# Two pairs of heads per round of an attention loop, with the 64-column products of both next to each other

### Which function is being tuned?

```python
q = (hidden_states @ Wq.T)                     # 16 heads of 128 + 64 (rotary)
ckv = hidden_states @ Wkva.T                   # 64 latent + 64 rotary
kv = _rms_norm(compressed_kv, kv_a_norm_weight) @ Wkvb.T
q_full = concat(q_nope, rope(q_pe)); k_full = concat(k_nope, rope(k_pe))
scores = einsum('bhqd,bhkd->bhqk', q_full, k_full) * SCALE
attn = softmax(where(causal, scores, min))
out = einsum('bhqk,bhkd->bhqd', attn, v) @ Wo.T
x = _layernorm(x + out)
x = _layernorm(x + (silu(x @ w_gate.T) * (x @ w_up.T)) @ w_down.T)
```

### What was edited?

A round of the loop now takes two pairs, `s` and `s+1`. TensorE does the transposes, queries and scores of both first and then `fold_b` of two pairs and `values` of two pairs in a row; `fold_turned` runs for two pairs before the loop and for the other two at the end of the first round. The transposed probabilities `pt` and the turned fold `at` are kept twice. The banks `o_bank`, `b_ps`, and `a_ps` (for the turned folds) are used in halves, one for each pair of a round, and `fold_turned` writes to `s_ps[0]`, after the maxima have been read from it. The orders of ScalarE, VectorE and GpSimd follow, and the splitting of the gate and up weights (`SPLIT_IN`) is placed by rounds of two. In the last two pairs, projections stand between the transposes, and `fold_b` and `values` come in one row. One weight load (`load_a(5)`) is issued before `load_f(0)`.

```diff
@@ -33,8 +33,7 @@
 WF = 2 * 2 * NC * P
 A_SLOTS, B_SLOTS, F_SLOTS = 4, 3, 3
 
-PROJECTED = {NP - 2: [0], NP - 1: [1, 2, 3]}
-SPLIT_IN = [[], [0], [1], [2], [3], [4], [], []]
+SPLIT_IN = {0: [0], 2: [1, 2], 4: [3, 4], 6: []}
 FIRST_POOL = 5
 TURNED = 4
 BY_TOKENS = 4
@@ -96,12 +95,12 @@
         ssq, msq, rms = (sb(n, [P, NT]) for n in ("ssq", "msq", "rms"))
         kt = sb("kt", [P, P])
         kt_hi, kt_lo = (sb(f"kt_{n}", [P, S], F32R) for n in ("hi", "lo"))
-        at = sb("at", [P, HID])
+        at = sb("at", [P, 2, HID])
         q0 = sb("q0", [P, 2, 2, P])
         q1_hi, q1_lo = (sb(f"q1_{n}", [P, 2, 2, P], F32R) for n in ("hi", "lo"))
         prob = sb("prob", [P, 2, 2, CAUSAL])
         nmax, rowsum, rrow = (sb(n, [P, 2, 2, NT]) for n in ("nmax", "rowsum", "rrow"))
-        pt = sb("pt", [P, 2, CAUSAL])
+        pt = sb("pt", [P, 2, 2, CAUSAL])
         o_hi, o_lo = (sb(f"o_{n}", [P, NP, S], F32R) for n in ("hi", "lo"))
         x_tok = sb("x_tok", [P, NT, HID])
         stats = sb("stats", [P, NT, 6])
@@ -179,14 +178,29 @@
         def q_bank(s):
             return early_q_ps if s == 1 else q_ps
 
+        def half(s):
+
+            return slice(s % 2 * S, (s % 2 + 1) * S)
+
         def o_of_ps(s):
-            return (s_ps[0] if s == NP - 2 else o_bank)[:, 0:S]
+            return s_ps[0][:, 0:S] if s == NP - 2 else o_bank[:, half(s)]
+
+        def both(s):
+
+            return s + 1 if s >= NP - 2 else s + 2 - s % 2
+
+        def b_of_ps(s):
+            return b_ps[:, half(s + 1)]
+
+        def at_of_ps(s):
+            return s_ps[0][:, half(s)]
 
         def fold_bank(s):
             return s_ps[0] if s == 1 else a_ps
 
         def fold_of_ps(s):
-            return fold_bank(s)[:, 0:NC * P].rearrange("p (c h l) -> p c h l", c=NC, h=2)
+            cols = half(s) if s >= TURNED else slice(0, NC * P)
+            return fold_bank(s)[:, cols].rearrange("p (c h l) -> p c h l", c=NC, h=2)
 
         def rope_of_raw(s):
             return wa_raw[:, s % A_SLOTS, WA_PE:WA].rearrange("p (c h d) -> p c h d", c=NC, h=2)
@@ -244,8 +258,8 @@
             load_b(0)
             load_b(1)
             load_a(4)
+            load_a(5)
             load_f(0)
-            load_a(5)
             load_b(2)
             load_a(6)
             load_f(1)
@@ -293,8 +307,9 @@
             def fold_turned(s):
 
                 pe.wait_ge(wa_loaded[s], 16)
+                pe.wait_ge(max_ready[0], 2 if s < TURNED + 2 else 4)
                 for h in range(2):
-                    last = nc.tensor.matmul(b_ps[h * LORA:(h + 1) * LORA, HID:2 * HID],
+                    last = nc.tensor.matmul(at_of_ps(s)[h * LORA:(h + 1) * LORA, :],
                                             wa_raw[:, s % A_SLOTS, WA_K + h * LORA:WA_K + (h + 1) * LORA],
                                             wa_raw[:, s % A_SLOTS, h * HID:(h + 1) * HID], start=True, stop=True)
                 last.then_inc(at_done, 1)
@@ -304,7 +319,8 @@
                 pe.wait_ge(at_ready, s - TURNED + 1)
                 pe.wait_ge(a_lo_ready, s)
                 for c in range(NC):
-                    last = nc.tensor.transpose(a_ps[:, c * P:(c + 1) * P], at[:, c * P:(c + 1) * P], ident[:, :])
+                    last = nc.tensor.transpose(a_ps[:, half(s)][:, c * P:(c + 1) * P],
+                                               at[:, s % 2, c * P:(c + 1) * P], ident[:, :])
                 last.then_inc(a_done, 1)
 
             def queries(s):
@@ -323,6 +339,8 @@
 
             def scores(s):
                 pe.wait_ge(q_lo_ready, s + 1)
+                if s in (2, 4):
+                    pe.wait_ge(at_ready, s)
                 i = s % 2
                 for h in range(2):
                     if s >= 1:
@@ -348,22 +366,22 @@
                     pe.wait_ge(pt_ready[h], s + 1)
                 if s == NP - 2:
                     pe.wait_ge(max_ready[0], NP)
-                elif s >= 1:
-                    pe.wait_ge(o_lo_ready, min(s, NP - 2))
+                elif s >= 2:
+                    pe.wait_ge(o_lo_ready, min(s - s % 2, NP - 2))
                 for k in range(NT):
                     cols = slice(0, S) if k == 0 else slice(S, CAUSAL)
                     for h in range(2):
                         last = nc.tensor.matmul(o_of_ps(s)[h * LORA:(h + 1) * LORA, k * P:S], ckv[:, k, 0:LORA],
-                                                pt[:, h, cols], start=(k == 0), stop=(k == NT - 1))
+                                                pt[:, s % 2, h, cols], start=(k == 0), stop=(k == NT - 1))
                 last.then_inc(o_done, 1)
 
             def fold_b(s):
 
                 pe.wait_ge(wb_loaded[s], 16)
                 if s >= 1:
-                    pe.wait_ge(b_lo_ready, s)
+                    pe.wait_ge(b_lo_ready, s - (s + 1) % 2)
                 for h in range(2):
-                    last = nc.tensor.matmul(b_ps[h * LORA:(h + 1) * LORA, 0:HID],
+                    last = nc.tensor.matmul(b_of_ps(s)[h * LORA:(h + 1) * LORA, :],
                                             wb_raw[:, s % B_SLOTS, h * LORA:(h + 1) * LORA],
                                             wb_raw[:, s % B_SLOTS, WB_O + h * HID:WB_O + (h + 1) * HID],
                                             start=True, stop=True)
@@ -434,24 +452,38 @@
             scores(1)
             fold_b(0)
             fold_turned(TURNED)
-
-            for s in range(NP):
+            fold_turned(TURNED + 1)
+
+            for s in range(0, NP - 2, 2):
                 transposes(s)
-                if s + TURNED < NP:
-                    turn_fold(s + TURNED)
-                if s == NP - 3:
+                if s + 4 < NP:
+                    turn_fold(s + 4)
+                queries(s + 3)
+                scores(s + 2)
+                transposes(s + 1)
+                if s + 4 < NP:
+                    turn_fold(s + 5)
+                else:
                     pe.wait_ge(q_lo_ready, NP)
                     open_sums(out_ps).then_inc(out_opened, 1)
-                if s + 2 < NP:
-                    scores(s + 2)
-                if s + 3 < NP:
-                    queries(s + 3)
-                if s + 1 < NP:
-                    fold_b(s + 1)
-                if s + TURNED + 1 < NP:
-                    fold_turned(s + TURNED + 1)
-                project(PROJECTED.get(s, []), [0])
+                scores(s + 3)
+                if s + 4 < NP:
+                    queries(s + 4)
+                if s == 0:
+                    fold_turned(TURNED + 2)
+                    fold_turned(TURNED + 3)
+                fold_b(s + 1)
+                fold_b(s + 2)
                 values(s)
+                values(s + 1)
+            transposes(NP - 2)
+            project([0, 1], [0])
+            transposes(NP - 1)
+            project([2], [0])
+            fold_b(NP - 1)
+            values(NP - 2)
+            values(NP - 1)
+            project([3], [0])
             project(range(4, NP), [0])
             project(range(NP - 1), [1])
 
@@ -558,19 +590,19 @@
 
             def pt_copy(s):
                 act.wait_ge(t_done[0], s + 1)
-                copy(pt[:, 0, :], t_ps[0][:, 0:CAUSAL]).then_inc(pt_ready[0], 1)
+                copy(pt[:, s % 2, 0, :], t_ps[0][:, 0:CAUSAL]).then_inc(pt_ready[0], 1)
 
             def o_high(s):
-                act.wait_ge(o_done, s + 1)
+                act.wait_ge(o_done, both(s))
                 copy(o_hi[:, s, :], o_of_ps(s)).then_inc(o_hi_ready, 1)
 
             def at_copy(s):
-                act.wait_ge(at_done, s - TURNED + 1)
-                copy(at[:, :], b_ps[:, HID:2 * HID]).then_inc(at_ready, 1)
+                act.wait_ge(at_done, 2 if s < TURNED + 2 else 4)
+                copy(at[:, s % 2, :], at_of_ps(s)).then_inc(at_ready, 1)
 
             def b_high(s):
-                act.wait_ge(b_done, s + 1)
-                copy(b_hi[:, s, :], b_ps[:, 0:HID]).then_inc(b_hi_ready, 1)
+                act.wait_ge(b_done, min(s + 1 + s % 2, NP))
+                copy(b_hi[:, s, :], b_of_ps(s)).then_inc(b_hi_ready, 1)
 
             def out_seed(t):
 
@@ -613,34 +645,47 @@
             q_parts(2)
             fold_hi(3)
             exps(1, 0)
-            at_copy(TURNED)
             b_high(0)
+            for s in (TURNED, TURNED + 1):
+                at_copy(s)
             pt_copy(0)
+            fold_hi(TURNED)
             exps(1, 1)
 
-            for s in range(NP):
-                if s >= 1:
+            for s in range(0, NP, 2):
+                if s >= 2:
                     pt_copy(s)
+                    if s + 4 < NP:
+                        fold_hi(s + 4)
+                    o_high(s - 2)
                     o_high(s - 1)
-                for j in SPLIT_IN[s]:
+                if s + 3 < NP:
+                    q_parts(s + 3)
+                for j in SPLIT_IN[s][:1]:
                     gate_up_high(j)
-                if s == NP - 3:
+                pt_copy(s + 1)
```

(103 more changed lines are left out.)

### Where does the old version spend its time?

The page is one execution under the profiler, slowest core; times in us unless marked ns, Lnnn a source line. Parts: engine busy times, 40 slices in busy tenths (PEclk is TensorE's granted clock), DMA queues, the critical chain, the costliest instruction groups (busy, mean ns, idle before and its releaser), DMA issues.

```text
span 82.2 us, 1742 instructions; the slowest of 8 cores (81.0 to 82.2 us)
## 1 busy us (share of the span) xinstructions
PE 75.5 (92%) x589; PEld 66.7 (81%) x589; DVE 50.5 (61%) x181; ACT 43.6 (53%) x148; POOL 40.6 (49%) x78
## 2 busy tenths in 40 slices
PE   4994999999999999999999999999999999999900
PEld 4993899996978969889797975989877899999800
DVE  3410764747838867878696996424445387993660
ACT  3201454785898796987989896310306127332000
POOL 5051698070499275191613418962089999100220
PEclk9999999999999999999999999999999999999996
DMA  0899999899972974029050700071000000000011
GB/s 0 280 185 267 307 279 324 319 340 285 259 293 21 309 242 145 0 35 372 13 155 0 263 0 0 0 211 52 0 0 0 0 0 0 0 0 4 8 64 64
DMA packets 3755, 10.47 MB, mean 127 GB/s; under 512 B 417, under 2 KB 674, under 8 KB 3746
## 3 DMA queue, kind: packets, MB, share of 16 engines
q1 hardware_dynamic: 3744, 10.36, 41.0%
q10 hardware_dynamic: 2, 0.00, 0.0%
HBM read 10.09 MB, written 0.26 MB: 126 GB/s over the span
## 4 chain that ended last, share of the span: by engine, by line
PE 81%; DMA 8%; DVE 3%; issue 2%; POOLq 1%; POOL 1%; ACT 1%; SPq 0%
DMA xw<-xw_dram 8%; PE t_ps L341 8%; PE o_ps L356 6%; PE b_ps L366 6%; PE q_ps L271 6%; PE q_ps L272 5%; PE q_ps L273 5%; PE s_ps L330 4%; PE s_ps L271 4%; PE s_ps L272 3%; PE s_ps L273 3%; PE o_ps L271 2%; PE a_ps L287 2%; PE b_ps L297 2%; PE o_ps L273 2%
## 5 line engine op out<-in xcount | busy, mean ns | idle before, releaser
L884 POOL TENSOR_SCALAR prob<-prob,rrow 128x128 f32<-128x128 f32 (+1 forms) x32 | 13.1, 426 | 19.0 <-DVE rrow L700 18.9
L554 ACT ACTIVATE prob<-prob,nmax 128x128 f32<-128x128 f32 (+1 forms) x32 | 14.2, 446 | 3.9 <-DVE nmax L693 3.9
L693 DVE CUSTOM_DVE_ANT_0 prob<-s_ps,mask 128x128 f32<-128x128 f32 (+1 forms) x32 | 9.8, 354 | 1.8 <-PE s_ps L273 1.8
L872 POOL TENSOR_TENSOR ff_lo<-ff_raw,ff_hi 128x512 fp32r<-128x512 f32 x7 | 9.0, 1289 | 0.6
L903 POOL TENSOR_TENSOR rstd<-vareps,mhalf 128x1 f32<-128x1 f32 x4 | 2.2, 550 | 12.7 <-DVE vareps L724 12.7
L271 PE MATMUL q_ps<-xt_hi,a_hi 128*128 128x256 f32 x28 | 8.0, 285 | 0.1
L272 PE MATMUL q_ps<-xt_lo,a_hi 128*128 128x256 f32 x28 | 7.9, 282 | 0.0
L273 PE MATMUL q_ps<-xt_hi,a_lo 128*128 128x256 f32 x28 | 7.9, 281 | 0.0
L341 PE MATMUL t_ps<-ident,prob 128*128 128x128 f32 x48 | 7.0, 282 | 0.0
L341 PEld LDWEIGHTS t_ps<-ident,prob 128*128 128x128 f32 x48 | 5.1, 140 | 1.6 <-issue 1.6
L330 PE MATMUL s_ps<-kt,q 128*128 128x128 f32 x32 | 6.2, 275 | 0.0
(11 more groups left out here) (191 smaller groups left out, 232.9 us busy)
## 6 DMA issues: line engine op xcount, KB each, us to landing
wa_raw<-wa_dram SPq DMA_DIRECT2D x8, 448.0 KB, 8.1
ff_raw<-wff_dram SPq DMA_DIRECT2D x6, 512.0 KB, 4.9
wb_raw<-wb_dram SPq DMA_DIRECT2D x8, 320.0 KB, 4.5
xw<-xw_dram SPq DMA_DIRECT2D x1, 384.0 KB, 6.6
x_tok<-x_dram SPq DMA_DIRECT2D x1, 256.0 KB, 5.5
out_dram<-y SPq DMA_DIRECT2D x2, 128.0 KB, 1.7
line<-line_dram ACTq DMA_DIRECT2D x1, 0.8 KB
```

The source lines that it names most:

```text
L554: last = nc.scalar.activation(prob[:, i, h, cols], prob[:, i, h, cols], ACT.Exp, bias=nmax[:, i, h, t:t + 1], scale=-1.0, accum_out=rowsum ...
L693: last = nc.vector.tensor_tensor_reduce(out=prob[:, i, h, cols], in0=s_ps[h][:, cols], in1=mask[:, (1 - t) * P:2 * P], scale=-SCALE, scala ...
L872: return nc.gpsimd.tensor_tensor(to, of, high.bitcast(F32), ALU.subtract)
L884: last = nc.gpsimd.tensor_scalar(prob[:, i, h, cols], prob[:, i, h, cols], rrow[:, i, h, t:t + 1], 1.0, ALU.mult, ALU.mult)
```

### What were the times without the change?

| | before |
|---|---|
| time, median of 3 runs (lowest to highest) | 84.75 us (83.47 to 85.2) |
| time of the profiled execution | 84.07 us |
| its span, slowest core (all cores) | 82.2 us (81.0 to 82.2) |
| PE busy | 75.5 us (92%) |
| DVE busy | 50.5 us (61%) |
| ACT busy | 43.6 us (53%) |
| POOL busy | 40.6 us (49%) |
| mean granted TensorE clock of the cores | 0.986 to 1.000 |
| chain that ended last | PE 81%, DMA 8%, DVE 3% |

### What happened to the run time?

The edit cost 2.9% of the run time.

| | before | after |
|---|---|---|
| time, median of 4 runs (lowest to highest) | 84.91 us (83.47 to 85.2) | 86.84 us (85.9 to 92.56) |
| time of the profiled execution | 84.07 us | 86.36 us |
| its span, slowest core (all cores) | 82.2 us (81.0 to 82.2) | 84.6 us (83.4 to 84.6) |
| PE busy | 75.5 us (92%) | 75.7 us (90%) |
| DVE, ACT, POOL busy | 50.5, 43.6, 40.6 us | 50.9, 44.7, 41.9 us |

The change made the kernel slower: ratio 1.029, 95% interval 1.024 to 1.035. The time is that of the slowest of eight cores: in many executions of every kernel here one core shows a lower granted clock (about 0.98) and runs some 1.5 us longer, in the one of 92.56 us two cores showed 0.83, and the ratio, which leaves the slow executions out, is therefore not the quotient of the medians.

The account below looks back on a forecast made before the run. The prediction took TensorE alone as the loop's bound: 1.5 us saved on changes of shape less 1.2 us of new waits leaves 0.3 us, perhaps a little more, so 84.75 becomes about 84.2 us, range 82.7 to 85.8.

Parts of the forecast that it names:

- TensorE alone is the bound: In the loop, TensorE is busy for a whole round of 5.28 us; VectorE has 4.14 and ScalarE 4.51 us of work.
- Ten visits to the narrow shape become five: TensorE's visits to products of 64 stationary columns fall from ten to five, at 0.30 us each, saving 1.5 us.
- 0.15 for each way: Going from 128 to 64 stationary columns on TensorE costs 0.15 us, and coming back about as much.
- The matmuls stay the same: On TensorE the matmuls themselves are unchanged by the change; no cost was forecast for their new order.
- Bunching adds 1.2 us of waits: Work bunched in double rounds and at the end makes TensorE wait 1.2 us in all.
- The first double round: The second head of pair 1 is normalised late, its reciprocal standing behind q_low(3) on VectorE: 0.4 us.
- The second and third double rounds: VectorE's first maxima come behind TensorE's wish, by 0.4 us in the middle round and 0.1 in the third.
- The end: At the end the seeds of the sums stand behind four exponentials and a split: 0.3 us.
- The strongest way to the other side: Low parts and late maxima put TensorE back 1 us per double round: 3 us of waits against 1.5 gained, 86.3 us.

### Why was the prediction wrong?

The main cause: the change took about 1.2 us of changes of shape off TensorE and put 3.87 us of waits in their place, 3.4 us of them for work in VectorE's queue or for what hangs on it. With two orders on VectorE mended (the reciprocal of pair 1, head 1, ahead of q_low(3), and the low parts of the weights behind the maxima), the stretch from the first `fold_b` to the first transpose of `x1` fell from 41.95 us to between 39.17 and 39.37, level with the 39.30 of the kernel before.

1. *TensorE alone is the bound.* Right for the kernel before: busy for the whole of each round, at a granted clock of 1.00. After the change it idles 1.29, 0.61 and 0.72 us in the three double rounds, at the same clock. That an engine has no idle time in one order of the work does not say that it has none in another: the others were 78 to 85% busy in a round before.

2. *Ten visits to the narrow shape become five, at 0.30 us each.* Right. By the starts of matmuls, the last wide product ahead of narrow ones takes 0.21 us instead of 0.12, the first fold 0.48 instead of 0.43, the last values 0.10 more than their 0.65, and the six transposes behind them 0.71 instead of 0.66: 0.29 us. (The forecast's 0.15 for each way was read from modelled durations, in which six transposes have 0.81 us, and its sum came out all the same.) With five visits more the kernel before became slower by 2.6% (2.0 to 3.2). The Trainium skill, TensorEngine Tiling (Array Packing), under Key Properties, says that a change of tiling mode drains TensorE; these runs agree that the change costs time, 0.29 us for going there and back, and do not show that it is the draining that takes it.

3. *The matmuls stay the same*, so nothing is added on TensorE. They do, but their new order costs 0.24 us. In each double round the queries now follow transposes. The first part of a three-part product takes 0.20 to 0.23 us when it follows a product on plain 32-bit data, and 0.12 otherwise. Before, queries followed scores, whose last part is of the same kind. Rows of the changed kernel:

```profile
32.60 0.38 PE L322 MATMUL a_ps<-ident,at 128*128 128x128 f32 x2
32.74 0.36 PE L285 MATMUL q_ps<-xt_hi,a_hi 128*128 128x256 f32 x1
32.94 0.28 PE L286 MATMUL q_ps<-xt_lo,a_hi 128*128 128x256 f32 x1
33.06 0.28 PE L287 MATMUL q_ps<-xt_hi,a_lo 128*128 128x256 f32 x1
```

   From 32.74 to 32.94 is 0.20 us and on to 33.06 is 0.12. Three such places are new. So 5 x 0.29 - 0.24 = 1.21 us was saved, not 1.5. Such a sum of starts is good to some 0.1 us: the first group behind a wait takes another 0.03 to 0.07, for one.

4. *Bunching adds 1.2 us of waits.* This is the step that failed: it adds 3.87 us, and 1.21 - 3.87 = -2.66 us is the measured loss (that it fits to the last digit is chance). Four places were named rightly, three of them with too small a size, and 0.81 us stood where none was named.

   - The first double round, 0.4 forecast, 1.44 measured. The chain of the changed kernel there:

```profile
22.72 0.39 ACT q L571
23.11 0.28 ACT q_hi L571
23.39 0.02 issue
23.42 0.42 DVE q_lo L721
23.84 0.08 DVE rrow L745
23.93 0.08 issue
24.01 1.32 POOL prob L938 x2
25.33 0.14 issue
25.46 0.52 PE t_ps L359 x3
```

     The exponentials of this head had ended at 22.5 us; its reciprocal waited 1.3 us in VectorE's queue for q_low(3), which waited for queries(3). Then the normalisation took 1.32 us, where it takes 0.82 by itself. Beside it VectorE ran a split of the weights, which reads two tensors from SBUF. With that split moved away the same two instructions took 0.82 us, though VectorE then ran maxima beside them. The Trainium skill, GPSIMD Engine Reference, under Specifications, says that GpSimd shares its interfaces to SBUF with VectorE and contends with instructions that have two SBUF inputs; the trace agrees, 1.32 against 0.82 us. Not all of the wait could be had back by one order: with only the reciprocal moved ahead, 0.77 us came back at scores(3), and the kernel still took 2.2% more than before.

   - The second and third double rounds, 0.4 and 0.1 forecast, 0.77 and 0.75 measured ahead of scores(5) and scores(7), and 0.29 ahead of queries(7), which was not forecast. VectorE's timeline in the second:

```profile
32.80 0.56 DVE L749 COPY pt<-t_ps 128x384 f32<-128x384 f32 x1 [2.29 <-PE t_ps L359]
33.44 0.42 DVE L721 TENSOR_TENSOR a_lo<-a_ps,a_hi 128x256 fp32r<-128x256 f32 x1
33.78 0.75 DVE L721 TENSOR_TENSOR b_lo<-b_ps,b_hi 128x256 fp32r<-128x256 f32 x2
34.44 0.75 DVE L721 TENSOR_TENSOR o_lo<-o_ps,o_hi 128x256 fp32r<-128x256 f32 x2
35.15 0.42 DVE L721 TENSOR_TENSOR q_lo<-q_ps,q_hi 128x256 fp32r<-128x256 f32 x1
35.67 0.69 DVE L721 TENSOR_TENSOR ff_lo<-ff_raw,ff_hi 128x512 fp32r<-128x512 f32 x1
36.28 0.28 DVE L738 CUSTOM_DVE_ANT_0 prob<-s_ps,mask 128x128 f32<-128x128 f32 x1
```

     Two pairs' worth of low parts, and a split that waits for ScalarE's high part, stand ahead of the maxima, which free the bank for the next scores. VectorE had idled for 2.29 us before this row of work, so it was not busy time but its place that cost. The forecast had added up the same row: a copy of 0.5 us, five or six low parts at 0.33 and a split of 0.68 make, with six, 3.16 us. It took 3.48 (32.80 to 36.28), as the copy took 0.64 to the next start and low parts had to wait for ScalarE's high parts; that is most of what the wait exceeds its forecast by. In the third double round the wait of this kind was longer: ahead of q_low(7), at 45.56 us, VectorE stood idle for 0.64 us, for ScalarE's copy of queries(7). And queries(7) were late themselves: they waited for q_low(6), which stood behind a split that took 1.08 us beside GpSimd's work instead of 0.69, and that 0.39 us is more than their whole wait of 0.29. Moving the low parts of the weights behind the maxima took 1.65 to 1.84 us off the stretch, which left it 0.8 to 1.0 us longer than before the change.

   - The end, 0.3 forecast for the seeds (copies on ScalarE with which the output sums start), 0.47 measured, but mostly elsewhere: 0.10 ahead of the projections, which need the seeds, and 0.37 ahead of transposes(7), not forecast, which wait for a copy on ScalarE behind them. The 0.15 us ahead of the first `fold_turned`, which now waits for the maxima of its bank (they end 0.15 us before it starts), was not forecast either.

5. *The strongest way to the other side: each double round 1 us back, 3 us of waits against 1.5 gained, 86.3 us.* This is nearly what happened: 3.87 us of waits, 86.84 us. Its size came in part by another way than it names, since the largest wait was not for maxima but for a late reciprocal and a slowed normalisation.

What would have been left of the saving in a better order is not settled. With two more orders mended (the low parts of the outputs behind the maxima, the last high parts of `b` behind a copy that TensorE waits for) the stretch still took 39.23 to 39.40 us, and the waits had moved to the seeds and to GpSimd. It normalised pairs 6 and 7 in one go of 4.19 us, 0.95 more than such work took before, while VectorE split weights beside it. That the 1.21 us cannot be kept by any order was not shown.

### What carries over to other kernels?

Doing two units of a pipeline per round saves the fixed costs between kinds of work on the critical engine, but doubles what stands in every other engine's queue ahead of the one result that the critical engine wants next. Walk each queue in its new order with measured start-to-start times, and put what the critical engine waits for next (here the maxima, which free a bank, and the reciprocals) ahead of what only has to be done some time (here the splits of the weights). Where that walk gives waits near the size of the saving, add to them the waits of chains across two queues (here low parts that wait for ScalarE's high parts) and the slowing of two engines beside each other (here GpSimd beside a split on VectorE), rather than take the sum as it stands.

### What did the runs show of the hardware?

- A visit of TensorE from products with 128 stationary columns to ones with 64 and back costs 0.29 us, spread over four places of 0.05 to 0.10 us each; five more of them in the kernel before, each with one more change from plain 32-bit to three-part products, cost 1.73 us, which the time follows (ratio 1.026).
- The first three-part product behind a plain 32-bit one of the same shape takes 0.20 us instead of 0.12.
- GpSimd's normalisation of a head took 1.32 us where VectorE ran an instruction with two inputs in SBUF for part of it, and 0.82 without. The other side is slowed too: such a split took 0.69 us by itself and 1.08 beside GpSimd's work in this row of the changed kernel:

```profile
41.66 1.08 DVE L721 TENSOR_TENSOR ff_lo<-ff_raw,ff_hi 128x512 fp32r<-128x512 f32 x1 [0.35 <-ACT ff_hi L571]
```
